# A graph attention layer on one core: the loop over pairs of blocks written out

**Trace summary.** How to read it: one execution, slowest core, us unless ns; L and a number is a source line. 1 busy time by engine, 2 the same in 40 slices (tenths; PEclk the granted TensorE clock), 3 DMA queues, 4 the chain that set the end, 5 groups by cost and what they waited for, 6 DMA issues and landing times.

```text
span 1857.7 us, 32686 instructions
## 1 busy us (share of the span) xinstructions
PE 1708.7 (92%) x10254; PEld 1252.4 (67%) x10286; DVE 1588.4 (86%) x2405; ACT 1299.7 (70%) x1733; POOL 474.1 (26%) x414
## 2 busy tenths in 40 slices
PE   6977779999989999899989998999989998999998
PEld 5874446666666767676667766776767666766777
DVE  7869899989889998989889898989889888989831
ACT  3547578777767777677778776786767776777732
POOL 1130112232222222222312232222222222223222
PEclk9976689999999999999999999999999999999999
DMA  5515556555645556565655555565656555555510
GB/s 201 204 47 207 206 199 210 185 208 190 208 168 179 194 190 218 171 221 181 211 174 191 191 191 186 193 217 175 210 172 221 176 181 186 181 209 192 188 47 23
DMA packets 96152, 339.04 MB, mean 183 GB/s; under 512 B 11747, under 2 KB 12067, under 8 KB 93926
## 3 DMA queue, kind: packets, MB, share of 16 engines
q1 hardware_dynamic: 95974, 336.82, 53.1%
HBM read 319.90 MB, written 16.88 MB: 181 GB/s over the span
## 4 chain that ended last, share of the span: by engine, by line
issue 61%; POOL 16%; PE 13%; DVE 6%; DMA 1%; ACT 1%; POOLq 0%; SPq 0%; ACTq 0%; DVEq 0%; PEldq 0%
POOL m_lo L447 10%; POOL arena L437 5%; PE bank L851 3%; PE bank L954 3%; PE bank L970 3%; DVE arena L717 2%; DVE arena L705 2%; PE bank L837 1%; PE bank L898 1%; PE bank L899 1%; POOL rstd L442 1%; DMA arena<-in_adj_tiles 1%; PE bank L908 1%; DMA arena<-in_fc_wt 1%; ACT mneg L525 0%
## 5 line engine op out<-in xcount | busy, mean ns | idle before, releaser
L524 ACT ACTIVATE mpos<-arena 128x1024 fp32r<-128x1024 bf16 x512 | 542.6, 1060 | 244.5 <-DVE arena L717 239.0
L717 DVE SCALAR_TENSOR_TENSOR arena<-arena 128x1024 bf16<-128x1024 int32 x512 | 678.5, 1325 | 34.4 <-DMA arena<-in_adj_tiles 5.7
L705 DVE TENSOR_SCALAR arena<-arena,negd 128x512 bf16<-128x512 f32 x1024 | 518.6, 548 | 55.0 <-ACT mneg L525 39.2
L525 ACT ACTIVATE mneg<-arena 128x1024 fp32r<-128x1024 bf16 x512 | 536.5, 1048 | 0.0
L898 PE MATMUL bank<-mpos,wpos 128*128 128x512 f32 x1024 | 454.6, 444 | 58.1 <-ACT mneg L525 38.3
L447 POOL TENSOR_TENSOR m_lo<-arena,m_hi 128x256 fp32r<-128x256 f32 x256 | 228.9, 899 | 861.3 <-ACT m_hi L534 861.3
L899 PE MATMUL bank<-mneg,wneg 128*128 128x512 f32 x1024 | 416.2, 406 | 0.0
L898 PEld LDWEIGHTS bank<-mpos,wpos 128*128 128x128 f32 x1024 | 201.3, 197 | 153.9 <-ACT mneg L525 79.7
L532 ACT ACTIVATE arena<-bank,fc_bias 128x256 f32<-128x256 f32 x256 | 119.6, 467 | 209.0 <-PE bank L954 160.2
L970 PE MATMUL bank<-fc_hi,m_hi 128*128 128x512 f32 x512 | 225.0, 439 | 23.1 <-POOL m_lo L447 22.5
L899 PEld LDWEIGHTS bank<-mneg,wneg 128*128 128x128 f32 x1024 | 202.1, 197 | 43.7 <-issue 12.5
(11 more groups left out here) (113 smaller groups left out, 1707.7 us busy)
## 6 DMA issues: line engine op xcount, KB each, us to landing
arena<-in_adj_tiles SPq DMA_DIRECT2D x512, 512.0 KB, 3.4
xin<-in_x SPq DMA_DIRECT2D x16, 1024.0 KB, 4.8
arena<-in_x SPq DMA_DIRECT2D x32, 512.0 KB, 4.5
out<-arena SPq DMA_DIRECT2D x32, 512.0 KB, 4.9
arena<-sac_dram SPq DMA_DIRECT2D x49, 256.0 KB, 7.0
arena<-in_fc_wt SPq DMA_DIRECT2D x2, 2048.0 KB, 9.9
fcw<-in_fc_wt SPq DMA_DIRECT2D x2, 128.0 KB, 3.2
arena<-in_fc_b SPq DMA_DIRECT2D x1, 256.0 KB, 4.4
```

Source lines behind the costliest of these rows:

```text
L524: act.activation(mpos[:, q % RM, :], src, ACT.Relu, scale=2.0).then_inc(masks, 1)
L525: act.activation(mneg[:, q % RM, :], src, ACT.Relu, scale=-2.0).then_inc(masks, 1)
L705: ins = dve.tensor_scalar(sign_ring[:, q % RS, u * BLK:(u + 1) * BLK], s_bc[:, par, :], negd[:, j:j + 1], 0.5, ALU.is_ge, ALU.subtract)
L717: dve.scalar_tensor_tensor(out=sign_ring[:, q % RS, :], in0=adj_ring[:, q % RA, :], scalar=0.0, in1=sign_ring[:, q % RS, :], op0=ALU.is_gt ...
```

**Old kernel.**

| what | before |
|---|---|
| time, median of 3 runs | 1860.34 us (1859.16 to 1862.06) |
| the profiled execution's own time | 1859.51 us |
| its span | 1857.7 us, 32686 instructions |
| TensorE matmul busy | 1708.7 us (92%) |
| VectorE busy | 1588.4 us (86%) |
| ScalarE busy | 1299.7 us (70%) |
| GpSimd busy | 474.1 us (26%) |
| data queue q1 | 336.82 MB, 53.1% of 16 engines |
| instruction queue q8 | 93 packets, 1.52 MB, 0.3% |
| instruction queue q14 | 85 packets, 0.70 MB, 0.1% |
| 652 to 754 us: TensorE, VectorE, ScalarE busy | 94.98, 91.46, 76.08 us, granted clock 0.98 |
| 754 to 856 us: TensorE, VectorE, ScalarE busy | 99.04, 93.49, 77.79 us, granted clock 1.00 |

**Computes.**

```python
h = _layernorm(x, ln1_g, ln1_b)
Wh = h @ W                                   # 8192 x 64
f_src = Wh @ a[:F_OUT, 0]
f_dst = Wh @ a[F_OUT:, 0]
e = f_src[:, None] + f_dst[None, :]
e = jnp.where(e >= 0, e, ALPHA * e)          # ALPHA = 0.2
att = jax.nn.softmax(jnp.where(adj > 0, e, MASK_VAL), axis=1)
h_prime = att @ Wh
attn_out = h_prime @ fc_w.T + fc_b
x = x + attn_out
h2 = _layernorm(x, ln2_g, ln2_b)
m = jax.nn.gelu(h2 @ fc1_w.T + fc1_b, approximate=False)   # 1024 wide
m = m @ fc2_w.T + fc2_b
return x + m
```

**Change tried.** The function `blocks` gives every engine's program its blocks in order. The loop of seven turns over blocks 2 to 15 becomes a Python loop, so that each of the 14 blocks is emitted by itself, with `ib` a Python integer: every wait and every address is then a constant, and no branch is left in the main part.

```diff
             emit(0, 0, True, ((False, False), (False, False)))
             emit(1, 1, True, ((False, True), (True, True)))
-            with eng.Fori(1, NB // 2) as bi:
-                emit(bi * 2, 0, True, ((True, True), (True, True)))
-                emit(bi * 2 + 1, 1, True, ((True, True), (True, True)))
+            for ib in range(2, NB):
+                emit(ib, ib % 2, True, ((True, True), (True, True)))
             emit(NB, 0, False, ((True, True), (True, True)))
             emit(NB + 1, 1, False, ((True, False), (False, False)))
```

**Outcome.** The kernel now needs 2.4% less time.

The straight code takes 1813.12 us (median of 4 runs, 1811.12 to 1821.38), against 1859.75 us for the kernel before in the same comparison: a ratio of 0.976 with a 95% interval of 0.9725 to 0.9795, some 47 us less. The forecast was 1843 us, range 1836 to 1851: the side was right, the size not half of what came.

The account below looks back on a forecast made before the run. The prediction took TensorE to bound the loop's stretch. Six branches at 14 to 17 us and about 1 us of register work led to 1860.3 less 17, so 1843 us, range 1836 to 1851.

Parts of the forecast that it names:

- six taken branches: Between the loop's turns: removing them was to gain 2.4 to 2.8 us each, 14 to 17 us in all.
- The failed step: In the loop's waits: register work was put at about 1 us, as no TensorE idle time inside a block showed it.
- The yardstick: In the chain: a block with the branch takes 104.4 us, one without 101.6; a turn is 2.4 us above two plain blocks.
- the dip behind the branch: First matmul group after the branch: 1.09 us against 0.73, so the clock has fallen and a little more is lost.
- The strongest way to the other side: In the 14 blocks: fetching straight code starves TensorE some 3 us each, giving 1885 us; slower had chance 0.03.

**Why the time fell by 47 us, and why the forecast said 17.**

In the same comparison the kernel before took 1859.75 us and the straight code 1813.12. The forecast was 17 us less: six taken branches at 2.4 to 2.8 us each, and 1 us for the register instructions that work out the waits of the loop.

**What was right.** The loop's branch stopped TensorE for 4 to 5 us at each of the six changes from one turn to the next, and straight code removes the stop. The kernel lies on the faster side.

**What gave the time.** The loop cost in three ways, and the lengths of blocks (from one block's first epilogue multiply on VectorE to the next block's) give each its size. A dip is a stretch of 3.4 us, twice that where it is called double, in which TensorE's granted clock was 1.2 and not 2.4 GHz. Blocks "with register work alone" are from a kernel with twelve blocks in a loop of two turns on every engine, so that nearly all have the loop's waits and no branch:

| cost | from | us |
|---|---|---|
| six taken branches, with the dip of the clock right behind | two blocks of one turn of the kernel before 102.82 + 101.27 us, less twice 100.30 for blocks with register work alone: 3.5 each | 21 |
| register work for the waits, on all engines | a block without branch or dip 100.30 us with it, 99.15 in the straight code: 1.15 in each of 14 blocks | 16 |
| dips of the clock 40 us into a block, five before and one after | 1.6 each (101.90 - 100.30), less 2.0 for the one after (101.20 - 99.15) | 6 |
| one dip of double length in the block from 1362.37 us | 103.65 us against 101.3 for its like | 2 |
| sum | | 45 |

Measured over the same blocks: 46.1 us. So the branches were the largest part, but less than half of the whole. The same prices give 12 x 1.15 + 3.5 + 7 x 1.6 - 2.0 = 26.5 us for the kernel with twelve blocks in a loop of two turns; measured, 26.9. That bears out the branch's price and the adding up, and no more, since 1.15 and 1.6 us are taken from that kernel.

**The failed step: register work was put at 1 us for the whole kernel.** The forecast argued that no idle time of TensorE inside a block was put down to it. It was 16 us. The register instructions take 32 to 40 ns each on the sequencers, and there are 82 per block on VectorE alone, 3.3 us of its sequencer's time; no row of the waits names them. VectorE, ScalarE and TensorE wait for one another in a ring here (over 400 to 1740 us of the kernel before ScalarE waited 175.2 us for VectorE's signs, TensorE's weight loads 23.0 us for ScalarE's masks, and ScalarE 109.6 us for TensorE's `fc1` sums), and what one does later the next one gets later. That the delay then stands in the list of waits under the engine waited for is a guess that the traces don't bear out throughout: VectorE waited 32.5 us for ScalarE's masks over some 13 blocks of the kernel before and 14.9 us over as many of the straight code, but only 17.2 us in a kernel where every engine but TensorE had the loop of seven turns. With the loop kept for twelve blocks on VectorE alone a clean block takes 99.81 us, with it on the other four engines alone 99.64, with it on all 100.30, and as straight code 99.15. So both shares add up, 0.66 and 0.49, and no single engine is "the" bound of this kernel, though TensorE is busy for 95.7 us and VectorE for 91.9 us of 99.15. Whether the additions cost the time, or the waits and addresses that are read from registers, no run separates.

**The yardstick was itself lengthened.** The branch was priced at 2.4 to 2.8 us by comparing pieces of the chain: 104.4 us over a block with it, 101.6 over one "without", and 205.6 us per turn over five turns. Both sides held more than that. The plain block had the register work in it and the tail of the branch: VectorE's step at 555.35 us comes 11.1 us later than the same step of the straight code and the one a block later, at 656.96 us, 13.6 later, 2.5 us lost where register work takes 1.15. The block with the branch held a dip of the clock from 478.6 us, for 1.6 us. Against twice 100.30 us the mean turn is 5.0 us longer: 3.5 for the branch, and 1.4 for three dips and the double one in five turns. Two plain blocks of 101.6 us are 2.6 us longer than two of 100.30, so that 3.5 + 1.4 - 2.6 = 2.3 us was left, about the forecast's 2.4. That it lies near 3.5 at all is luck: two errors partly cancelled. And all that plain blocks lost was invisible to a comparison between the blocks of the loop. A block of straight code with the same work was nowhere in the kernel before: blocks 0, 1, 16 and 17 have less in them.

**The clock outside the branch was not looked at.** The forecast spoke of the dip behind the branch only. Five more lay 40 us into a block, behind the stop of TensorE for the split of the Gelu output. In the straight code the stop is 1.70 to 1.73 us in thirteen blocks, none with a dip, and 1.80 us in one, with a dip. Kernels with some engine in a loop had two to seven such dips, and in blocks with VectorE's register work the stop was 1.88 to 1.91 us where no dip stood ahead of it in the block; with that of the other engines alone it was 1.79 to 1.80. Over the fourteen blocks of each of the eight kernels traced, it was 1.77 to 1.91 us in 69 blocks, 33 of them with a dip, 1.70 to 1.76 us in 23 and at most 1.03 us in 20, none of them with one. So register work lengthens the stop, and some of these 6 us are probably its cost as well. What makes a stop of 1.90 us end in a dip or not stays open: no run kept the block's length and changed the stop. The 6 us are the price of the dips that the traces show, and their number may differ between executions; in the four runs of the straight code the mean granted clock was 0.975, 0.975, 0.967 and 0.976, and the run at 0.967 was the slowest, 1821.38 us.

**The strongest way to the other side did not happen.** Straight code was to starve TensorE for want of instructions. The instruction queues moved less, 1.71 MB against 2.22, and TensorE's matmuls have no row of idle time without a releaser left. What the branch waits for is an instruction fetch by the Trainium skill, page "Runtime: NRT & Kernel Launch", section "Instruction fetch mechanics": a sequential prefetch hides the fetch of long code, and a taken branch to code outside the loaded part has to fetch before it can go on. The traces here agree: taken, TensorE's branch takes 3.4 to 4.8 us, and 83 ns where it falls through; between 536 and 545 us of the kernel before, around one such branch, five instruction packets stand in the queues, against one between 526 and 535 us and none between 638 and 647, where no branch is taken:

```profile
q14 instruction: 3, 0.02, 1.5%
q8 instruction: 2, 0.03, 1.3%
```

That the fetch is the wait was not tested by itself.

**Who has to leave the loop.** With the loop of seven turns on TensorE alone the kernel takes 1842.7 us, on VectorE alone 1844.3, on all engines but TensorE 1845.8, on all 1863.1, on none 1818 by the ratio. One engine left in the loop gives back over half of the gain, since the others wait for it: from 3.4 us for TensorE's branch with its dip and from 2.2 us for VectorE's, six times, and more dips besides. The two add up to more than the 3.5 us of the branch on all engines, so they overlap.

**What to carry to other kernels.**

Price a loop by three things: the taken branch on every engine of the ring (here 3.5 us per turn), the register instruction ahead of a wait on a loop-dependent value (32 to 40 ns each; with all engines in the loop they and what comes with them cost 1.15 us per block of 99 us here, though no row of the waits names them), and the clock. Where engines wait for one another in a ring, count the sequencer's own instructions per step; the list of waits doesn't show them. And before an ordinary block serves as the yardstick for a costly one, ask what the change would take from the ordinary one too.

**What was not expected of the hardware.**

Register work on different engines cost additively: 0.66 us per block for VectorE's and 0.49 us for the other four together, 1.15 us for all. A taken branch of VectorE's program holds the block up for 2.3 us although the branch instruction itself shows only 55 to 63 ns; TensorE's shows its 3.4 to 4.8 us in full. And behind stops of TensorE of 1.77 to 1.91 us the clock fell to 1.2 GHz for 3.4 us in 33 blocks, which cost 1.6 to 2.0 us in the blocks priced here, and stayed at 2.4 GHz in 36 others; the length of the stop alone doesn't tell which.
